# Projection products of two attention layers, on the whole array or on four groups of 32 columns

**Profile.** How to read it: one execution, slowest core, us unless ns; L and a number is a source line. 1 busy time by engine, 2 the same in 40 slices (tenths; PEclk the granted TensorE clock), 3 DMA queues, 4 the chain that set the end, 5 groups by cost and what they waited for, 6 DMA issues and landing times. The chain is left out here.

```text
span 1727.1 us, 26636 instructions
## 1 busy us (share of the span) xinstructions
PE 1658.7 (96%) x8648; PEld 832.9 (48%) x8648; DVE 1071.3 (62%) x2232; ACT 846.9 (49%) x1653; POOL 746.2 (43%) x669
## 2 busy tenths in 40 slices
PE   9899999999999999999999967999999999998998
PEld 6333333333334554788888833333333333336664
DVE  5887888778875773222222267788787787863221
ACT  1377767776663331222222210666666767653543
POOL 5847565756102776111111157766766643000000
PEclk9899999999999999999999988999999999998999
DMA  7454555355317201899999677888777745204000
GB/s 203 78 94 104 112 113 104 84 110 101 59 32 262 96 22 32 285 349 348 350 350 353 227 221 129 152 167 147 151 156 157 137 93 100 64 13 159 0 0 12
DMA packets 121215, 247.27 MB, mean 143 GB/s; under 512 B 24467, under 2 KB 25875, under 8 KB 120725
## 3 DMA queue, kind: packets, MB, share of 16 engines
q1 hardware_dynamic: 90804, 186.21, 41.0%
q0 software_dynamic: 20480, 42.04, 11.9%
q10 hardware_dynamic: 9824, 17.70, 2.9%
HBM read 153.05 MB, written 40.47 MB: 112 GB/s over the span
## 5 line engine op out<-in xcount | busy, mean ns | idle before, releaser
L849 DVE TENSOR_REDUCE a1mx<-a1sc 128x1 f32<-128x512 f32 x512 | 331.6, 683 | 94.2 <-PE a1sc L601 93.1
L849 DVE TENSOR_REDUCE a0mx<-a0sc 128x1 f32<-128x512 f32 x512 | 327.9, 683 | 80.5 <-PE a0sc L601 80.0
L788 ACT ACTIVATE a1probs<-a1st 128x512 f32<-128x512 f32 x512 | 277.6, 594 | 149.3 <-PE a1st L622 146.3
L788 ACT ACTIVATE a0probs<-a0st 128x512 f32<-128x512 f32 x512 | 277.6, 594 | 149.1 <-PE a0st L622 146.7
L1333 PEld LDWEIGHTS m0up<-m0gxT,m0w 128*128 128x128 f32 x1536 | 181.4, 192 | 31.6 <-issue 31.4
L1333 PE MATMUL m0up<-m0gxT,m0w 128*128 128x128 f32 x1536 | 182.0, 275 | 1.6 <-ACT m0gxT L1398 1.6
L1578 POOL DMA_INDIRECT m0gx<-token_rows,m0tokens x64 | 61.0, 954 | 238.3 <-PE m0tp L1312 227.8
L636 PE MATMUL a1o_ps<-a1probs,a1vz 128*32 128x512 f32 x1024 | 138.1, 612 | 0.2 <-ACT a1probs L788 0.2
L636 PE MATMUL a0o_ps<-a0probs,a0vz 128*32 128x512 f32 x1024 | 138.1, 612 | 0.2 <-ACT a0probs L788 0.2
L622 PE MATMUL a1st<-a1qst,a1kst 49*128 49x512 f32 x512 | 130.5, 503 | 7.3 <-DMA a1qst<-a1mrow 7.2
L622 PE MATMUL a0st<-a0qst,a0kst 49*128 49x512 f32 x512 | 130.2, 502 | 5.5 <-DMA a0qst<-a0mrow 5.5
(11 more groups left out here) (273 smaller groups left out, 2604.9 us busy)
## 6 DMA issues: line engine op xcount, KB each, us to landing
m0w<-in_gate_up SPq DMA_DIRECT2D x64, 768.0 KB, 6.2
m0w<-in_down SPq DMA_DIRECT2D x64, 256.0 KB, 6.7
expert_rows<-m0eo ACTq DMA_DIRECT2D x64, 256.0 KB, 7.1
a0kst<-a0halves SPq DMA_DIRECT2D x96, 128.0 KB, 4.4
a1kst<-a1halves SPq DMA_DIRECT2D x96, 128.0 KB
a0qst<-a0halves SPq DMA_DIRECT2D x93, 128.0 KB, 4.5
a1qst<-a1halves SPq DMA_DIRECT2D x93, 128.0 KB
m0w<-in_down SPq DMA_DIRECT2D x64, 128.0 KB, 8.4
```

The source lines that it names most:

```text
L788: nc.scalar.activation(probs[g % PROBS][:, 2 * pair + e, :], st[:, n % BANKS, :], ACT.Exp, scale=scale).then_inc(exp_set, 1)
L849: dve.tensor_reduce(mx[q % 2][:, col:col + 1], sc[:, sc_use[gs, j] % BANKS, :], AX.X, ALU.max, negate=True).then_inc(max_set, 1)
```

**Timings so far.**

| what | us |
|---|---|
| time, median of 3 runs (1728.25 to 1728.77) | 1728.37 |
| the profiled execution's own time | 1728.89 |
| its span in the profile | 1727.1 |
| TensorE busy (PE) | 1658.7 |
| TensorE weight loads (PEld) | 832.9 |
| VectorE busy (DVE) | 1071.3 |
| ScalarE busy (ACT) | 846.9 |
| GpSimd busy (POOL) | 746.2 |

**Task.**

```python
q = einsum("oc,bct->bot", Wq, layernorm(x)) + bq
k = einsum("oc,bct->bot", Wk, context) + bk
v = einsum("oc,bct->bot", Wv, context) + bv
# 16 heads of 16 channels
scores = einsum("bhkt,bhks->bhts", q, k) * 0.25
out = einsum("bhts,bhks->bhkt", softmax(scores), v)
x = x + einsum("oc,bct->bot", Wo, out) + bo
```

**Change tried.** Each projection product is cut into four, one for each group of 32 columns of weights, written to 32 partitions of the same bank. The moving operand of all four is the same. The product of the output bias (`bo`) stays as it was, as do the scores and the weighing.

```diff
+COLUMNS = 32
...
+            def in_columns(out, stationary, moving, start, stop):
+
+                for j in range(0, 128, COLUMNS):
+                    mm = pe.matmul(out[j:j + COLUMNS], stationary[:, j:j + COLUMNS], moving, start=start, stop=stop)
+                return mm
+
             def product(name, b, bank, c):
...
-                    mm = pe.matmul(bank[:], w[:, c, 128 * t:128 * (t + 1)], src[:, c, :],
-                                   start=(c == 0), stop=(c == CT - 1))
+                    mm = in_columns(bank[:], w[:, c, 128 * t:128 * (t + 1)], src[:, c, :], c == 0, c == CT - 1)
...
                     for k in range(CT):
-                        mm = pe.matmul(bank[:, C * c:C * (c + 1)], context[p][:, k, 128 * mt:128 * (mt + 1)],
-                                       wv[:, k, :], start=(k == 0), stop=(k == CT - 1))
+                        mm = in_columns(bank[:, C * c:C * (c + 1)], context[p][:, k, 128 * mt:128 * (mt + 1)],
+                                        wv[:, k, :], k == 0, k == CT - 1)
...
-                    mm = pe.matmul(bank[:], wo[:, c, 128 * t:128 * (t + 1)], (rfull if b == B - 1 else att)[:, c, :],
-                                   start=(c == 0), stop=(c == CT - 1))
+                    mm = in_columns(bank[:], wo[:, c, 128 * t:128 * (t + 1)],
+                                    (rfull if b == B - 1 else att)[:, c, :], c == 0, c == CT - 1)
```

**After the run.** Faster: a run takes 0.55% less time than it did.

The changed kernel takes 1720.74 us (median of 5 runs, 1717.79 to 1723.12) against 1728.77 us before (5 runs, 1728.25 to 1733.74). The ratio is 0.9945, with a 95% interval of 0.9928 to 0.9961: 9.5 us faster, between 6.7 and 12.4. In a second session the same kernel took 1719.96 us against 1730.06 us, ratio 0.9943 (0.9930 to 0.9956).

A forecast was written before the change was run, and what follows sets the result against it. The prediction took TensorE to set the pace in both stepping loops. 220 halves at 0.07 us gave 15.4 us, less 1 to 2 us taken back by VectorE, with little ahead of the loops: 1714 us, range 1705 to 1725.

The forecast's parts named there:

- TensorE sets the pace of the loops: Stepping loops of both attention layers: TensorE busy 380.76 of 385 us, so a half costs what it delays the next scores.
- a half falls by about 0.07 us: Projection halves in the loops: from 1.06 us to the weighing's 0.99 us, about 0.07 us off each.
- The count of 220 halves in the loops: Both layers' loops: some 110 of each layer's 128 halves lie inside, 220 in all, worth 15.4 us.
- VectorE takes back 1 to 2 us: Stepping loops: VectorE has some 19% free; its maxima, where they bunch, take back 1 to 2 us of the gain.
- little from the halves ahead of the loops: Halves ahead of the loop: counted for little, with no size given.
- The strongest way to slower: v halves: 16 pairs at 0.118 us take 1.89 us, 0.83 more; about 1765 us; slower by over 0.2%: chance 0.09.
- both sized terms: In the loops: 15.4 us gained from 220 halves at 0.07 us, and 1 to 2 us taken back by VectorE's maxima.

**Why the prediction was right, and where its sum was off.**

**The main cause is the first weight load of each half.** The kernel went from 1728.77 to 1720.74 us mainly because that load became shorter. In the loop a projection half stands between scores that use 48 or 49 of the array's 128 rows. There its first load is recorded at the half's own start, no more than 0.002 us ahead of its first instruction, in all 96 halves from 115 to 512 us; the second load, behind an instruction of the same shape, comes 0.43 us ahead of its own (0.21 in a v half). So the first load is paid in full. A load of 128 columns lasts 0.188 us in the profile, one of 32 columns 0.108, and four groups load side by side, 0.020 us from the first start to the last; a half takes 0.996 us in place of 1.056, which is the 0.080 less the 0.020. Over the 200 halves from 115 to 512 and from 1100 to 1541 us that is 12.1 us. With two groups of 64 columns the load lasted 0.135 us, the two groups started 0.007 apart and the half took 1.009: 0.053 less 0.007. The gain goes by the length of the load, while the end of the half, 0.52 us from the last second instruction to the scores, is the same in all three.

**Forecast: TensorE sets the pace of the loops, being busy for 380.76 of 385 us.** Right enough for what a half is worth, but not the whole of it. With VectorE's maxima cut to 256 of 512 scores and the products left on the whole array the kernel took 1707.45 us against 1727.35, 19.9 less: VectorE, busy for four fifths of the loop, holds up TensorE by more than the column groups save.

**Forecast: a half falls by about 0.07 us, read from the weighing that already ran on four groups.** Right in kind and in order of size. It was read from single starts printed to 0.01 us; the mean of all halves was 0.060. The count of 220 halves in the loops was right to a few: 216, of which 200 stand in the two stretches above. So this term was 12.1 us there, an estimate of 13 for all 216, and not 15.4. That the load was what the shape saves was not in the forecast, which named no cause for the weighing's shorter time.

**Forecast: VectorE takes back 1 to 2 us.** This is the term that was most mis-sized in proportion: 3.5 us were given back, 1.46 in the first loop and 2.07 in the second, and much of it not to VectorE. Where four new heads begin, the next plain scores need a bank that ScalarE frees with its copy of the turned maxima; TensorE's wait for that copy rose from 4.6 to 5.4 us in the first loop, and that for VectorE from 5.4 to 6.2; in the second they rose from 7.4 to 8.8 and from 10.6 to 10.9. With VectorE's maxima cut to 256 of 512 scores in both kernels (1700.68 us with groups, 1707.45 without) the first loop still gave back 1.80 us: TensorE's wait for the copy was 9.3 us on the whole array and 11.2 with groups. The profile before had both waits; the forecast went by VectorE's busy share alone.

**Forecast: little from the halves ahead of the loops.** Held. With groups there alone the time was 1729.42 us, ratio to before 0.9995 (0.9983 to 1.0007); with groups in the loops alone 1719.56 us, as much as with the full change (1719.96 in the same session).

**The strongest way to slower, short pairs of load and instruction that can't be fed faster than 0.118 us each.** It didn't come about: a v half of 16 pairs takes 1.00 us, 0.063 a pair. Pairs of different groups run beside one another, starting 0.007 us apart.

**The sum.** 1714 us were forecast, with 1705 to 1725; 1720.74 were measured. Halves less what is given back make 8.6 us in the two stretches; 9.5 to 9.9 were timed, with intervals of some 2.5 us to either side. Luck has a share in it: both sized terms erred towards faster, by 2.4 and 2 us, and the lower clock of the kernel before, which the forecast didn't have, gave some of it back.

A part of the timed gain goes with the granted clock. Its mean is 0.979 over 21 executions of the kernel before and 0.983 over 12 with groups in the loops (the full change and groups in the loops only, same session), and among the 21 a clock higher by 0.001 goes with 0.65 us less (a straight line through them): an estimate of 2 us. Where in the executions without a profile the clock was low isn't shown. One place is known from the profiles, near 1330 us of the second loop: the clock is low there in both kernels whose loops are on the whole array with full maxima, and in none of the five profiles with groups in the loops. It cost the kernel before 2.7 us against the changed one, and the other, with groups ahead of the loops alone, about 1.5. With VectorE's maxima cut on the whole array it was gone, so VectorE's hold-up just ahead of it takes part; but the changed kernel has that hold-up too and keeps its clock, and why isn't settled.

**What to carry to other kernels.**

In this kernel a weight load that couldn't hide behind a running product was paid in full, and that came about wherever a half followed scores, which use the array in another shape. There, groups of 32 columns shortened the exposed load (0.188 to 0.108 us) at the cost of 0.020 us for four starts in place of one. With groups ahead of the loops alone, where whole-array products stand side by side, nothing that the timing resolves was gained (ratio 0.9995, 0.9983 to 1.0007). Before booking such a gain, list what the next instruction waits for at every place of the step: at a place where ScalarE's copy ended last, the 0.07 us of the half came back as 0.07 us of wait. And try what the other engines are worth: VectorE, with a fifth of its time free, held up twice what the groups saved.

**What had not been expected of the hardware.**

Weight loads hid only behind work of the same or nearly the same shape. From 115 to 512 us the first load of every half behind scores, and of every pair of scores behind a half, is recorded no more than 0.002 us ahead of its own instruction; a load behind an instruction of its own product leads by up to 0.43 us, one of plain scores (48 rows) behind shifted scores (49 rows) by 0.23.

The loads at the very front, where a k product is followed by a keep-warm product on the whole array (start, duration, idle before), before and after:

```profile
13.26 0.19 PEld L566 LDWEIGHTS a0misc<-a0context,a0wk 128*128 128x128 f32 x1 [0.24 <-issue]
13.69 0.19 PEld L647 LDWEIGHTS a0sc<-a0wk 128*128 128x128 f32 x1 [0.24 <-issue]
```

```profile
14.16 0.13 PEld L552 LDWEIGHTS a0misc<-a0context,a0wk 128*32 128x32 f32 x4 [0.30 <-issue]
15.13 0.30 PEld L653 LDWEIGHTS a0sc<-a0wk 128*128 128x128 f32 x2 [0.84 <-issue]
```

On the whole array throughout, a load starts every 0.43 us under the running product. With groups, the whole-array load behind them starts 0.97 us after the last four, and the k unit takes 1.85 us to the start of the keep-warm in place of 1.72. The Trainium skill ("TensorEngine Tiling (Array Packing)", section "Key Properties") states that a change of tiling mode drains TensorE; the trace agrees, with a load idle for 0.84 us in place of 0.24.

Within one shape, four groups start within 0.02 us of one another, and their next weights are in flight 0.06 us after the start of the half.

The granted clock ahead of the second loop differed between profiles: from 1005 to 1050 us its mean was 0.81 in the kernel before, 0.80 with groups in the loops alone, 0.71 with the full change and 0.73 with groups ahead of the loops alone. With whole-array products and VectorE's maxima cut it was 0.73 at the same place, so these profiles don't show that groups lower it. It cost no time at the end that the runs resolve.
